# Second attention of a two-layer block: place of the routing's gelu, of a table load, and order of VectorE's and GpSimd's work

**Profile.** How to read it: one execution, slowest core, us unless ns; L and a number is a source line. 1 busy time by engine, 2 the same in 40 slices (tenths; PEclk the granted TensorE clock), 3 DMA queues, 4 the chain that set the end, 5 groups by cost and what they waited for, 6 DMA issues and landing times.

```text
span 1218.0 us, 17008 instructions
## 1 busy us (share of the span) xinstructions
PE 1006.4 (83%) x4796; PEld 794.2 (65%) x4796; DVE 823.1 (68%) x2552; ACT 648.5 (53%) x1287; POOL 637.3 (52%) x599
## 2 busy tenths in 40 slices
PE   4999999978879999998665599997388863999980
PEld 3878887766757888886444477775256652777770
DVE  6777777656577777776544477765488843777774
ACT  4656555675545655554110376665366611676763
POOL 1665666632226666665477266656016664466661
PEclk9999999998899999999555699998699975999995
DMA  9960000000000000000011667662311115667637
GB/s 325 413 246 0 0 0 0 1 1 0 2 0 1 1 0 0 0 0 1 25 49 52 222 237 244 226 211 78 105 36 36 37 40 205 204 220 251 227 116 220
DMA packets 44918, 122.79 MB, mean 101 GB/s; under 512 B 8240, under 2 KB 21168, under 8 KB 38960
## 3 DMA queue, kind: packets, MB, share of 16 engines
q1 hardware_dynamic: 34864, 101.24, 23.2%
q0 software_dynamic: 9984, 20.73, 5.4%
HBM read 31.25 MB, written 42.27 MB: 60 GB/s over the span
## 4 chain that ended last, share of the span: by engine, by line
PE 43%; POOL 16%; DVE 12%; issue 11%; DMA 10%; ACT 7%; POOLq 0%; DVEq 0%; SPq 0%; ACTq 0%
PE bank L794 9%; PE bank L796 8%; PE bank L795 8%; DMA y_rows<-ysb,to_row 8%; POOL slot_rows L495 6%; POOL y_rows L515 6%; PE bank L800 4%; POOL lo L464 4%; PE bank L857 2%; DVE lo L1751 2%; DMA y_pairs<-y_rows 1%; PE bank L1040 1%; PE bank L1135 1%; PE bank L1144 1%; DVE ysb L1720 1%
## 5 line engine op out<-in xcount | busy, mean ns | idle before, releaser
L464 POOL TENSOR_TENSOR lo<-work,hi 128x512 fp32r<-128x512 f32 (+1 forms) x176 | 227.5, 1293 | 176.2 <-ACT hi L597 176.1
L515 POOL DMA_INDIRECT y_rows<-ysb,to_row x184 | 186.6, 1014 | 159.9 <-DVE ysb L1720 116.0
L597 ACT ACTIVATE hi<-work 128x512 fp32r<-128x512 f32 (+1 forms) x176 | 111.0, 630 | 101.2 <-DVE work L1416 100.7
L495 POOL DMA_INDIRECT slot_rows<-row,pos x128 | 125.0, 976 | 61.2 <-issue 34.9
L1406 DVE TENSOR_TENSOR work<-work,bank 128x512 f32<-128x512 f32 (+1 forms) x176 | 120.4, 684 | 53.2 <-ACT work L603 46.8
L794 PE MATMUL bank<-xh,w_high 128*128 128x512 f32 (+1 forms) x352 | 141.3, 401 | 2.2 <-ACT work L603 1.5
L1751 DVE TENSOR_TENSOR lo<-work,hi 128x512 fp32r<-128x512 f32 x184 | 126.8, 691 | 21.2 <-ACT hi L672 17.6
L796 PE MATMUL bank<-xh,w_low 128*128 128x512 f32 (+1 forms) x352 | 139.3, 396 | 0.0
L795 PE MATMUL bank<-xl,w_high 128*128 128x512 f32 (+1 forms) x352 | 139.0, 395 | 0.0
L670 ACT ACTIVATE work<-bank,staged 128x512 f32<-128x512 f32 x184 | 129.8, 706 | 8.4 <-PE bank L796 8.1
L1416 DVE TENSOR_TENSOR work<-work,bank 128x512 f32<-128x512 f32 (+1 forms) x176 | 120.4, 684 | 12.8 <-DVE work L1406 2.1
(11 more groups left out here) (223 smaller groups left out, 2331.5 us busy)
## 6 DMA issues: line engine op xcount, KB each, us to landing
staged<-experts SPq DMA_DIRECT2D x46, 1028.0 KB, 5.0
slot_rows<-row SPq DMA_DIRECT2D x1, 19008.0 KB, 51.8
xg<-slot_rows SPq DMA_DIRECT2D x46, 264.0 KB, 4.0
y_pairs<-y_rows SPq DMA_DIRECT2D x16, 512.0 KB, 5.0
experts_raw<-w_all SPq DMA_DIRECT2D x2, 2048.0 KB, 14.0
y_rows<-ysb,to_row POOLq DMA_INDIRECT x184, 2.4
w_raw<-w_all SPq DMA_DIRECT2D x4, 520.0 KB, 7.8
slot_rows<-row,pos POOLq DMA_INDIRECT x128, 2.3
```

Of the source, the lines that this page charges most:

```text
L464: nc.gpsimd.tensor_tensor(lo[0:M, n, :], work[0:M, 1, n, :], hi[0:M, n, :].bitcast(F32), ALU.subtract).then_inc(s_ul, 1)
L495: nc.gpsimd.indirect_dma_start(to, bass.IndirectOffsetOnAxis(pos[:, q % ROW_RING, j, k:k + 1], 0), row[:, q % ROW_RING, j, :], None).then_ ...
L515: nc.gpsimd.indirect_dma_start(y_rows[:], bass.IndirectOffsetOnAxis(to_row[:, t % 4, b:b + 1], 0), ysb[:, t % 2, b, :], None).then_inc(m_s ...
L597: A(hi[0:M, n, :], work[0:M, 1, n, :], ACT.Copy).then_inc(s_uh, 1)
```

**Old kernel.**

| | us |
|---|---|
| median of three runs (lowest to highest) | 1220.85 (1220.45 to 1224.01) |
| profiled execution, its own time | 1219.86 |
| span of the profiled execution | 1218.0 |
| busy TensorE / VectorE / ScalarE / GpSimd | 1006.4 / 823.1 / 648.5 / 637.3 |
| row scatters of both routings (line 495, 128 of them) busy | 125.0 |

**Task.**

```python
def _L1_attn_ref(x, Wq, bq, Wk, bk):
    q = einsum('bsd,ed->bse', x, Wq) + bq
    k = einsum('bsd,ed->bse', x, Wk) + bk
    attn = softmax(einsum('bse,bte->bst', q, k) / sqrt(d_model), axis=-1)
    attn = eye(S) + attn
    attn = attn - mean(attn, axis=-1, keepdims=True)
    return einsum('bst,btd->bsd', attn, x)

def _L1_ffn_ref(x, Wr1, br1, Wr2, br2, W1, b1, W2, b2):
    h = gelu(x @ Wr1.T + br1, approximate=False)          # routing
    probs = softmax(h @ Wr2.T + br2, axis=-1)
    w, idx = top_k(probs, 2)
    ...                                                    # out = sum of w * expert(x)

x = x + 0.5 * _L0_ffn_ref(_layernorm(x), ...)
x = x + _L0_attn_ref(_layernorm(x), ...)
x = x + 0.5 * _L0_ffn_ref(_layernorm(x), ...)
x = x + 0.5 * _L1_ffn_ref(_layernorm(x), ...)
x = x + _L1_attn_ref(_layernorm(x), ...)
x = x + 0.5 * _L1_ffn_ref(_layernorm(x), ...)
```

**Modification.** In the L1 attention and the routing that runs with it:

- ScalarE computes the routing's gelu right after the step's exponentials, and loads the exponentials' table after the copies of keys and queries of the next step.
- TensorE computes the routing's logits before the keys and queries of the step.
- VectorE takes the steps of norm, choice and row norm in turns, likewise those of norm and place, and those of the next group's routing norm and the addition of expert results. The mean of the attention weights becomes the constant `2.0 / SEQ`, so that two operations of 128x4 fall away.
- GpSimd issues three scatters, a power for the routing, three scatters, a power for the attention's norm, two scatters; before, it took the attention's power first and the routing's power after four scatters.

```diff
             def attn1_and_route():
                 power(a1["ve1"], a1["rstd1"], 0, 0)
                 power(a1["ve1"], a1["rstd1"], 1, 1)
-                for n in range(GROUPS + 3):
-                    if 1 <= n < GROUPS - 1:
-                        power(a1["ve1"], a1["rstd1"], n + 1, (n + 1) % 2)
+                power(a1["ve1"], a1["rstd1"], 2, 0)
+                copies = [(j, k) for j in range(TILES) for k in (0, 1)]
+                for n in range(1, GROUPS + 3):
                     if n >= 3:
-                        send_rows(GROUPS + n - 3, (0, 1))
-                    if 1 <= n <= GROUPS:
+                        send_part(GROUPS + n - 3, copies[0:3])
+                    if n <= GROUPS:
                         route_power(GROUPS + n - 1)
                     if n >= 3:
-                        send_rows(GROUPS + n - 3, (2, 3))
+                        send_part(GROUPS + n - 3, copies[3:6])
+                    if n < GROUPS - 2:
+                        power(a1["ve1"], a1["rstd1"], n + 2, n % 2)
+                    if n >= 3:
+                        send_part(GROUPS + n - 3, copies[6:8])
...
                     A(attn[:, 0, p, :], bank[p][:], ACT.Identity, bias=cst("bq1")).then_inc(a1["qT"], 1)
+                    if n >= 3:
+                        A(warm[:], ones[:, 0:2], ACT.Exp)
                     if second:
                         transposed(n - 1, 1 - p)
...
                     ins.then_inc(a1["e"], 1)
+                    if n >= 2:
+                        route_gelu(GROUPS + n - 2, bank[2 + p])
                     if norm and second:
                         ahead1(n + 1, 1 - p)
                     if n + 2 < GROUPS:
                         scale_y(0, n + 2)
-                    if n >= 2:
-                        route_gelu(GROUPS + n - 2, bank[2 + p])
-                        if norm:
-                            A(warm[:], ones[:, 0:2], ACT.Exp)
...
-                    if 1 <= n < GROUPS:
-                        start_a1(n, p)
                     if n >= 3:
                         pe.wait_ge(a1["e"], min(n, GROUPS))
                         if n > GROUPS:
                             pe.wait_ge(m_pos, q - 2)
                         route_logits(q - 1, bank[5 - p])
+                    if 1 <= n < GROUPS:
+                        start_a1(n, p)
...
+            def norm_steps(q):
                 b = q % ROW_RING
                 dve.wait_ge(m_rstd, q + 1)
                 if q >= ROW_RING:
                     dve.wait_ge(m_rows[b], 16 * 2 * TILES * (q // ROW_RING))
                     dve.wait_ge(m_T, q - ROW_RING + 1)
-                normed(lambda j: tile_of(q % GROUPS, j), 2 + q % 2, row[:, b]).then_inc(m_xn, 1)
+                yield from normed_steps(lambda j: tile_of(q % GROUPS, j), 2 + q % 2, row[:, b], m_xn)
...
                     ch.mark(V.reciprocal(rinv[:, p, :], rsum[:, p, :]))
                     yield
                     ch.need()
-                    ch.mark(V.tensor_tensor(mx[:, 4 + p, :], rsum[:, p, :], rinv[:, p, :], ALU.mult))
-                    yield
-                    ch.need()
-                    ch.mark(V.tensor_scalar(mx[:, 6 + p, :], mx[:, 4 + p, :], 1.0, 1.0 / SEQ, ALU.add, ALU.mult))
-                    yield
-                    ch.need()
                     for j in range(TILES):
                         cols = slice((j % 2) * SEQ, (j % 2 + 1) * SEQ)
                         last = V.tensor_scalar(work[:, p, 2 + j // 2, cols], work[:, p, j // 2, cols],
-                                               rinv[:, p, j:j + 1], mx[:, 6 + p, j:j + 1], ALU.mult, ALU.subtract)
+                                               rinv[:, p, j:j + 1], 2.0 / SEQ, ALU.mult, ALU.subtract)
...
                 def step(n):
                     p, q = n % 2, GROUPS + n - 2
-                    if n >= 3:
-                        route_choose(q - 1, bank[5 - p])
-                    if 2 <= n < GROUPS + 2:
-                        route_norm(q)
+                    none = lambda: iter(())
+                    norms = layer_norm(n + 1, 1 - p) if 1 <= n < GROUPS - 1 else none()
+                    all_of(in_turns(variance_of(norms, 3),
+                                    choose_steps(q - 1, bank[5 - p]) if n >= 3 else none(),
+                                    norm_steps(q) if 2 <= n < GROUPS + 2 else none()))
                     if n < GROUPS:
-                        one = Chain(dve, s["one"], n * 4)
-                        norms = layer_norm(n + 1, 1 - p) if 1 <= n < GROUPS - 1 else iter(())
-                        some(norms, 3)
+                        one = Chain(dve, s["one"], n * 2)
                         all_of(maximum(one, n, p))
-                        all_of(norms)
-                    if n >= 3:
-                        route_place(q - 1, bank[5 - p])
+                    all_of(in_turns(norms, place_steps(q - 1, bank[5 - p]) if n >= 3 else none()))
                     if n < GROUPS:
                         all_of(weights(one, n, p))
                     if 1 <= n <= GROUPS:
                         update(n - 1, 1 - p)
                         dve.wait_ge(s["two"], n)
-                        route_head(q + 1)
-                    if n + 2 < GROUPS:
-                        combine(0, n + 2)
+                    all_of(in_turns(head_steps(q + 1) if 1 <= n <= GROUPS else none(),
+                                    combine_steps(0, n + 2) if n + 2 < GROUPS else none()))
+
+                def variance_of(norms, n):
+                    for _ in range(n):
+                        next(norms, None)
+                        yield
```

More of the change, by code:

```diff
@@ L240, in program @@
         m_ids, m_live, m_to = sem("m_row_ids"), sem("m_live_slots"), sem("m_result_rows")
-        m_ys, m_sofar, m_cnt, m_tile, m_below, m_exp, m_share = (sem("m_" + n) for n in ("y_scaled", "so_far", "counts", "tile_list", "below", "exp", "shares"))
+        m_y0, m_ys, m_sofar, m_cnt, m_tile, m_below, m_exp, m_share = (sem("m_" + n) for n in ("first_added", "y_scaled", "so_far", "counts", "tile_list", "below", "exp", "shares"))
         m_w = [sem(f"m_staged{b}") for b in range(STAGES)]
@@ L487, in _, with send_rows, send_part @@
             front0(0, 0, 0, 0)
-            def send_rows(q, tiles):
+            def send_rows(q, tiles=range(TILES)):
+                send_part(q, [(j, k) for j in tiles for k in (0, 1)])
+            def send_part(q, part):
                 to = slot_rows[:].rearrange("a (b c) -> (a b) c", c=ROW)
@@ L492, in send_rows @@
                 pool.wait_ge(m_pos, q + 1)
[L493 to L496, removed]
+                for j, k in part:
+                    nc.gpsimd.indirect_dma_start(to, bass.IndirectOffsetOnAxis(pos[:, q % ROW_RING, j, k:k + 1], 0),
+                                                 row[:, q % ROW_RING, j, :], None).then_inc(m_rows[q % ROW_RING], 16)
             def route_power(q):
@@ L1238, in normed, with normed_steps @@
                 return last
+            def normed_steps(src, p, to, done):
+                for j in range(TILES):
+                    last = V.tensor_scalar(to[:, j:j + 1, 0:D], src(j), mv[:, p, j, 0:1], rstd[:, p, j:j + 1],
+                                           ALU.subtract, ALU.mult)
+                    if j < TILES - 1:
+                        yield
+                last.then_inc(done, 1)
+                yield
             def stats(ch, m, g, p):
@@ L1388, in layer_norm @@
                 dve.wait_ge(a1["rstd1"], n + 1)
-                normed(lambda j: tile_of(n, j), p).then_inc(a1["xn"], 1)
+                yield from normed_steps(lambda j: tile_of(n, j), p, xn[:, p], a1["xn"])
             def some(steps, n):
@@ L1522, in route_head, with head_steps @@
             def route_head(q):
+                all_of(head_steps(q))
+            def head_steps(q):
                 p = 2 + q % 2
@@ L1525, in route_head @@
                     last = V.bn_stats(st[:, p, j, :], tile_of(q % GROUPS, j))
-                then(last)
+                mch.mark(last)
+                yield
+                mch.need()
                 for j in range(TILES):
                     last = V.bn_aggr(mv[:, p, j, :], st[:, p, j, :])
-                then(last)
+                mch.mark(last)
+                yield
+                mch.need()
                 plus_eps(p).then_inc(m_ve, 1)
+                yield
             def route_norm(q):
+                all_of(norm_steps(q))
+            def norm_steps(q):
                 b = q % ROW_RING
@@ L1537, in route_norm, with choose_steps @@
                     dve.wait_ge(m_T, q - ROW_RING + 1)
-                normed(lambda j: tile_of(q % GROUPS, j), 2 + q % 2, row[:, b]).then_inc(m_xn, 1)
+                yield from normed_steps(lambda j: tile_of(q % GROUPS, j), 2 + q % 2, row[:, b], m_xn)
             def route_choose(q, src):
+                all_of(choose_steps(q, src))
+            def choose_steps(q, src):
                 g, p = q % GROUPS, q % 2
```

(44 more changed lines are left out.)

**Effect.** Change in run time: -0.55%.

The changed kernel takes 1214.81 us (median of 17 runs, 1211.83 to 1221.23), the kernel before beside it 1221.61 us (17 runs, 1217.42 to 1226.36). The ratio is 0.9945, 95% interval 0.9929 to 0.9961: 6.8 us or 0.55% faster.

What follows compares the result with a forecast made beforehand. It took a loop through several engines, with ScalarE's loads and gelu in it, to bound the second attention's step; 6 to 7 us from steps plus about 2 us earlier positions: 1220.85 - 9 gives 1212 us, range 1205 to 1218.

Steps and rivals of the forecast that it cites:

- gain of 9 us: Whole kernel: 6 to 7 us from shorter steps plus about 2 us from the first group's earlier positions.
- ScalarE's 3.24 us: End of a second-attention step: table load, gelu, load back, 1.28 + 0.68 + 1.28 us; most was to leave the loop.
- the 2 us a step: Second attention: a step of 15.54 us was to become 13.5 us, 2 us less.
- the next bounds: Behind ScalarE's part in a step: VectorE's 13.19 us less two tiny operations and some gaps; GpSimd's some 12 us.
- The step's size: Second attention: 13.5 us a step, for some three to four of the seven intervals between groups.
- 6 to 7: Shorter steps over some three to four of the seven intervals between groups: 6 to 7 us saved.
- The 2 us from earlier first positions: Before the first scatters: the first group's row positions come earlier, saving about 2 us.
- the last intervals gain nothing: Last intervals between groups, where attention has ended: they keep their latency chain.
- Half of the 17.0 us of GpSimd's waits: GpSimd's waits for row positions, first scatter to last: the 9 us gain was put at half of 17.0 us.
- The rival to the slow side: Late gelu or GpSimd power holds up all: one more microsecond in each of seven steps, 1228 us; slower, chance 0.06.

**Why the prediction was right, and what it had wrong.**

The measured cause first. Two loops of nearly equal length held a step of the second attention at 15.2 to 15.5 us. One runs through ScalarE's table load, gelu and table load (1.28 + 0.68 + 1.28 us) ahead of keys, queries and scores. The other runs from GpSimd's attention power, issued behind eight scatters, through VectorE's norm to the row positions and back to the scatters: 12.39 us of GpSimd's work without a wait and 2.76 us up to the next scatter are the whole of a 15.15 us step of the kernel before. The change cuts both. In the first three intervals, 45.84 us before, ScalarE's and TensorE's part alone saved 0.3 us, GpSimd's new order alone 0.6 us, the two together 3.1 us, and with VectorE's shorter work 5.6 us. TensorE's mean granted clock in these intervals was 0.85 with ScalarE's and TensorE's part alone and 1.00 with the two together; what that part alone would save at the full clock is not shown, but two of its three steps are the sum of the second loop, which TensorE has no part in. Over the whole stage, from the landing of the expert results to the last scatter, the savings were 0.8, 0.4, 5.6 and 6.1 us, from one profile each, in which the last intervals alone differ by about 1 us with TensorE's granted clock. The kernel became 6.8 us faster (0.9945, 0.9929 to 0.9961).

- The forecast of 1212 us in a range of 1205 to 1218 held: 1214.81 us. Its gain of 9 us was 2 us too large.
- That ScalarE's 3.24 us leaves the chain was right: in the changed kernel neither the loads nor the gelu lie in the chain of a steady step. With this part taken back, the change brings nothing (the stage 1.2 us longer than before, the kernel's ratio 0.9993). But the 3.24 us were read from one step: over three steps of the kernel before, the second load lay in the chain in two.
- What the prediction had wrong is why the step would shorten: it put the 2 us a step down to ScalarE's part leaving the loop, up to the next bounds, VectorE's and GpSimd's own work. The bound right behind was the second loop, at 14.8 us. With ScalarE's and TensorE's part alone the kernel gained 2.3 us, with an interval that includes no gain. The prediction gave GpSimd's new order no share; taken back in the changed kernel, it costs 3.8 us of the 5.6 us in the first three intervals, and added to ScalarE's part it saves 2.8 us there. The bound that it named does hold once both loops are cut: in the changed kernel a step of 12.84 us is GpSimd's own chain, some 12.1 us of work and 0.75 us up to the next scatter. So the number held for the whole change, with a cause that was half of the true one, and that is in part luck.
- The profile of before had the sign: GpSimd's last wait before a group was for positions, 2.76, 2.90 and 2.76 us after its power, and in two of these three steps VectorE's norm started 0.17 us late, waiting for that power.
- The step's size, 13.5 us for three to four intervals, was too long for two of them, 12.84 and 12.81 us, where VectorE's part counts: its busy time per step fell from 13.19 to 12.13 us, and without it the steps were 14.2 to 14.3 us. The first interval came out at 14.59 us, and the fourth at 12.83 us, longer than the 12.33 us before. In both, VectorE waited 1.7 to 1.8 us for TensorE, whose granted clock had fallen to 0.50. The four together gave 5.1 us where 6 to 7 were forecast.
- The 2 us from earlier first positions were 0.95 us.
- That the last intervals gain nothing was right in sum, 46.21 us from the fifth on before and 46.14 after. It is a sum of two shifts: the fifth became 0.84 us shorter and the sixth 1.07 us longer, the sixth at a lower granted clock (0.57 in place of 0.81 over the last update of the attention).
- "Half of the 17.0 us of GpSimd's waits" for positions did go, 17.0 to 8.2, but 5.5 us came back as waits for variances at the powers (1.9 to 7.4). A wait that goes from one line is only a gain if it does not appear at another line of the same engine.
- The rival to the slow side, a gelu or a power that comes late and holds up all, did not come in the steady steps: in the changed kernel from 927.51 to 953.16 us VectorE waited for GpSimd nowhere. It came once, in the fourth interval, where VectorE's row norm waited 0.87 us for GpSimd's power, which had itself waited for the late variance.

**What to carry to other kernels.**

Where two loops through the engines' orders are nearly equal, cutting one can measure as almost nothing: here 0.3 and 0.6 us alone over three steps, 3.1 us together. Before discarding a part, look for what the freed time runs into. On an engine that issues a long row of transfers, a short operation that another engine needs for the next row's data belongs in the middle of the row, not behind it; with the other loop cut, its place was worth 2.8 to 3.8 us over three steps here. A fair sign of such a loop is an engine that waits for a result a fixed time after its own last operation, here 2.76 us in step after step; add that time to the engine's own work, and see whether the sum is the step.

**What the runs showed of the hardware.**

- A switch of ScalarE's table cost 1.28 us and hardly more: in the changed kernel the exponentials' last record ends at 927.02, the load runs from 927.04 to 928.32, the gelu starts at 928.34. The Trainium skill, "ScalarE: Activation LUTs", section "What ACT_TABLE_LOAD costs", gives about 1283 ns for the load, which agrees, and a drain of about 1380 ns beside it, which no trace here shows: from the exponentials' end to the gelu's start it is 1.32 us in all.
- One indirect scatter of 128 rows took GpSimd 0.96 us and 0.30 us of issue; in the changed kernel a scatter whose positions came just as GpSimd got to it started 0.75 us after the one before had ended, in place of 0.30.
- VectorE's small operations that follow from one another start at least their own length apart: in the kernel with ScalarE's and TensorE's part alone the four operations on positions, of 0.17 to 0.23 us, start 0.21 to 0.26 us apart. Taking chains in turns kept VectorE busy for less time: 12.13 us in a step, in place of 12.77 us for the same operations one chain after the other.
- TensorE's granted clock fell from the upper of its two levels (2.4 GHz) to the lower (1.2 GHz) for some microseconds in places that differ from kernel to kernel. In the changed kernel TensorE had stood idle for 1.07 us up to 948.71 us and was then busy; from 951.60 to 954.30 us the clock was 0.50, and four matmuls of the attention's update took 1.06 us in place of 0.61. Without VectorE's turns the engine had stood idle for 1.11 us in the same place, and the clock stayed at 1.00. Why the one fell and the other did not is not shown.
